# Gate products in halves of 64 rows, and other banks for two products of the first pass

### What is the reference?

```python
for t in range(2):                                   # L2: two rounds
    m_in = concatenate([hv[src], hv[dst], he], 1)
    a = segment_sum(m_in @ W_msg[t] + b_msg[t], dst)
    gi, gh = a @ W_ih[t] + b_ih[t], hv @ W_hh[t] + b_hh[t]
    i_r, i_z, i_n = split(gi, 3); h_r, h_z, h_n = split(gh, 3)
    r, z = sigmoid(i_r + h_r), sigmoid(i_z + h_z)
    n = tanh(i_n + r * h_n)
    hv = (1 - z) * n + z * hv
x = layernorm(x + L0(x)); x = layernorm(x + L1(x)) # L0: attention, L1: three SAGE layers
x = layernorm(x + hv);    x = layernorm(x + L3(x)) # L3: an MLP on edges, mean by node
```

### What does the change do?

In the first pass the wait for `rows_out4` and `rows_out5` (the copy out of PB) moves from gate r's product to gate z's; the last rows' product of edge tiles goes into PB instead of PA, and the wait for `row_normed` moves from the turning in of the next rows to behind their first centring, ahead of the variance, which writes PB. In d4 and d5 gates r and z of an edge tile come from four products of 64 rows: the weights of r and z stand side by side in 128 columns, once in each half of the partitions, and PA gets both gates of the lower half of the rows, PB those of the upper half. Four sigmoids of 64 partitions then bring them to R and Z. The block weights `ih_r` and `ih_z` are no longer loaded; `hh_rz` and `ih_rz` are.

```diff
--- before.py
+++ after.py
@@ -57,6 +57,8 @@
     gru = lambda r: [f"{s}{r}" for s in ("gate_r", "gate_z", "gate_n", "sig_r", "sig_z", "reset", "tanh",
                                          "diff", "scaled", "hidden")]
     src_row = ["row_product", "row_squared", "row_variance", "row_rstd", "row_normed"]
+    gru_in = lambda r: [f"{s}{r}" for s in ("gates_rz", "gate_n", "sig_low", "sig_r", "sig_z", "reset", "tanh",
+                                            "diff", "scaled", "hidden")]
     by_row = ["row_product", "row_centred", "row_squared", "row_variance", "row_rstd", "row_normed"]
     save = lambda l: [f"turned_out{l}", f"rows_out{l}"]
     chain = (["turned_in", "x_in"] + norm(0) + sage(0) + sage(1) + sage(2) + norm(4) + gru(0) + gru(1)
@@ -71,9 +73,9 @@
         ("d1", TE, ["turned_in", "mean"] + sage(0) + save(2)),
         ("d2", TE, ["turned_in", "mean"] + sage(1) + save(3)),
         ("d3", TE, ["turned_in", "mean"] + sage(2) + norm(4) + save(4)),
-        ("d4", TE, ["turned_in", "turned_edge", "times_degree", "message", "message_in", "reset_sum"] + gru(0)
+        ("d4", TE, ["turned_in", "turned_edge", "times_degree", "message", "message_in", "reset_sum"] + gru_in(0)
          + save(5)),
-        ("d5", TE, ["turned_in", "turned_edge", "times_degree", "message", "message_in", "reset_sum"] + gru(1)
+        ("d5", TE, ["turned_in", "turned_edge", "times_degree", "message", "message_in", "reset_sum"] + gru_in(1)
          + ["summed"] + norm(5) + save(6)),
         ("d6a", TE, ["turned_in", "src_in", "turned_edge", "edge_in", "end_state", "hidden_mm", "hidden_relu0",
                      "hidden_relu1", "message", "message_in"]),
@@ -207,7 +209,7 @@
 
         NT = 10
         names = (["wr0", "wr1", "wr2", "wfc", "wl0", "wl1", "wl2", "wn", "w1x", "w1e", "w2", "wres"]
-                 + [f"{n}{t}" for t in range(2) for n in ("msg_s", "msg_d", "msg_e", "ih_r", "ih_z", "ih_n",
+                 + [f"{n}{t}" for t in range(2) for n in ("msg_s", "msg_d", "msg_e", "ih_rz", "ih_n", "hh_rz",
                                                           "hh_r", "hh_z", "hh_n")])
         wraw = sb("wraw", [P, len(names), P])
         wat = {n: wraw[:, i, :] for i, n in enumerate(names)}
@@ -271,8 +273,11 @@
             load_block(f"msg_s{t}", m[0:2 * D, :].rearrange("(n k) f -> k n f", n=2))
             load_block(f"msg_e{t}", one(m[2 * D:, :]))
             load_block(f"msg_e{t}", one(a["L2_gnn_b_msg"][t:t + 1, :]), 4)
-            load_block(f"ih_r{t}", a["L2_gnn_W_ih"][t].rearrange("k (n f) -> k n f", n=3))
+            load_block(f"ih_n{t}", one(a["L2_gnn_W_ih"][t][:, 2 * D:]))
             load_block(f"hh_r{t}", a["L2_gnn_W_hh"][t].rearrange("k (n f) -> k n f", n=3))
+            for name, w in (("ih", a["L2_gnn_W_ih"][t]), ("hh", a["L2_gnn_W_hh"][t])):
+                for h in range(H):
+                    weight_loads.append((wraw[h * D:h * D + D, names.index(f"{name}_rz{t}"), :], w[:, 0:2 * D]))
         w3 = a["L3_gnn_W1"]
         for h in range(H):
             weight_loads += [(w3s[h * D:h * D + D, :], w3[0:D, :]), (w3d[h * D:h * D + D, :], w3[D:2 * D, :]),
@@ -451,7 +456,7 @@
             mm(PB[B][:, 0:NI], flip, raw_float, start=True, stop=True).then_inc(ids_turn, 1)
             pe.wait_ge(ids_turn, 3)
 
-            def row_product(ph, t, bs, order, pairs, waits):
+            def row_product(ph, t, bs, order, pairs, waits, bank=PA):
 
                 for b in bs:
                     for w in waits:
@@ -459,7 +464,7 @@
                     for q in range(Q):
                         for k, (st, w) in enumerate(pairs):
                             tokens = st[b][:, q * P:(q + 1) * P] if order == "any" else st[b][:, q::Q]
-                            last = mm(PA[b][:, q * P:(q + 1) * P], tokens, w, start=(k == 0), stop=(k == len(pairs) - 1))
+                            last = mm(bank[b][:, q * P:(q + 1) * P], tokens, w, start=(k == 0), stop=(k == len(pairs) - 1))
                     last.then_inc(sem_of(ph, "row_product"), per(ph))
 
             def turn_in(ph, t, b, src, bank, order, stage):
@@ -505,14 +510,22 @@
 
                     product(ph, t, bs, PB, [(wat["wres"], X)], "residual_mm", ["rstd1"])
 
-            def gates(ph, t, bs, r, st, waits, msg):
-                m = lambda g: [(wat[f"ih_{g}{r}"], MSG)] if msg else []
-                more = ["message_in"] if msg else []
-                product(ph, t, bs, PA, [(wat[f"hh_r{r}"], st)] + m("r"), f"gate_r{r}", waits + more)
-                product(ph, t, bs, PB, [(wat[f"hh_z{r}"], st)] + m("z"), f"gate_z{r}", [])
-
-                for b in bs:
-                    wait(pe, ph, f"sig_r{r}", t, b)
+            def gates(ph, t, bs, r, st, waits, msg, bank_waits=()):
+                if msg:
+                    for b in bs:
+                        for w in waits + ["message_in"]:
+                            wait(pe, ph, w, t, b)
+                        for k, (w, x) in enumerate(((wat[f"hh_rz{r}"], st), (wat[f"ih_rz{r}"], MSG))):
+                            for h, bank in enumerate((PA, PB)):
+                                half = slice(h * D, h * D + D)
+                                last = mm(bank[b][:, :], w[half, :], x[b][half, :], start=(k == 0), stop=(k == 1))
+                        last.then_inc(sem_of(ph, "gates_rz"), per(ph))
+                else:
+                    product(ph, t, bs, PA, [(wat[f"hh_r{r}"], st)], f"gate_r{r}", waits)
+                    product(ph, t, bs, PB, [(wat[f"hh_z{r}"], st)], f"gate_z{r}", bank_waits)
+
+                for b in bs:
+                    wait(pe, ph, f"sig_low{r}" if msg else f"sig_r{r}", t, b)
                     last = mm(PA[b][:, :], wat[f"hh_n{r}"], st[b][:, :], start=True, stop=True)
                     if msg:
                         wait(pe, ph, f"sig_z{r}", t, b)
@@ -526,12 +539,16 @@
                         turn_out(ph, t, bs, st, order, level, after)
                 for b in bs:
                     (wait_loaded if is_nodes(ph) else wait_gathered)(pe, ph, t, b)
-                    if not is_nodes(ph) and not (isinstance(t, int) and t + b < 2):
-                        wait_before(pe, ph, "row_normed", t, b, back=2)
                     turn_in(ph, t, b, rows, PB if is_nodes(ph) else PA, order, "turned_in")
                 if not is_nodes(ph):
                     yield
-                norm_of(ph, t, bs, 0, [(centre[:, :], X)], ["x_in"])
+                product(ph, t, bs, PA, [(centre[:, :], X)], "centred0", ["x_in"])
+                if not is_nodes(ph):
+
+                    for b in bs:
+                        if not (isinstance(t, int) and t + b < 2):
+                            wait_before(pe, ph, "row_normed", t, b, back=2)
+                variance(ph, t, bs, 0)
                 yield
                 out_of(1, X, "normed0")
                 sage_layer(ph, t, bs, 0, ["normed0"], False)
@@ -545,17 +562,17 @@
                 norm_of(ph, t, bs, 4, [(wc["wfc"], Y), (centre[:, :], X)], ["added2"])
                 yield
                 out_of(4, X, "normed4")
-                gates(ph, t, bs, 0, X, ["normed4"] + ["rows_out4"] * saving, False)
+                gates(ph, t, bs, 0, X, ["normed4"], False, ["rows_out4"] * saving)
                 yield
                 out_of(5, Y, "hidden0")
-                gates(ph, t, bs, 1, Y, ["hidden0"] + ["rows_out5"] * saving, False)
+                gates(ph, t, bs, 1, Y, ["hidden0"], False, ["rows_out5"] * saving)
                 yield
                 if is_nodes(ph):
                     norm_of(ph, t, bs, 5, [(centre[:, :], Y)], ["summed"])
                     yield
                     row_product(ph, t, bs, order, [(X, wc["wn"])], ["normed5"])
                 else:
-                    row_product(ph, t, bs, order, [(Y, centre[:, :])], ["summed"])
+                    row_product(ph, t, bs, order, [(Y, centre[:, :])], ["summed"], PB)
                     yield
                 yield
 
@@ -722,10 +739,23 @@
 
             def gates(ph, t, bs, r, msg):
                 need_tables(GATES)
-                per_tile(ph, t, bs, f"sig_r{r}", [f"gate_r{r}"],
-                         lambda b: fn(R[b][:, :], PA[b][:, :], ACT.Sigmoid, bias=gate_b[:, 2 * r:2 * r + 1]))
-                per_tile(ph, t, bs, f"sig_z{r}", [f"gate_z{r}"],
-                         lambda b: fn(Z[b][:, :], PB[b][:, :], ACT.Sigmoid, bias=gate_b[:, 2 * r + 1:2 * r + 2]))
+                def sigmoid(b, gate, h, bank):
+
+                    from_ = slice(gate * D, gate * D + D)
+                    return fn((R, Z)[gate][b][h * D:h * D + D, :], bank[b][from_, :], ACT.Sigmoid,
+                              bias=gate_b[from_, 2 * r + gate:2 * r + gate + 1])
+                if msg:
+                    for b in bs:
+                        wait(act, ph, f"gates_rz{r}", t, b)
+                        sigmoid(b, 0, 0, PA)
+                        sigmoid(b, 1, 0, PA).then_inc(sem_of(ph, "sig_low"), per(ph))
```

(13 more changed lines are left out.)

### What does the profiler show before the change?

One profiled execution on the slowest core, in us unless ns is written; L12 is line 12 of the kernel. 1 busy time (PEld: TensorE's weight loads), 2 busy tenths in 40 slices (PEclk: granted clock), 3 DMA queues, 4 the chain that ended last, 5 costly groups with the idle time before them and its releaser, 6 DMA issues.

```text
span 5062.9 us, 54139 instructions
## 1 busy us (share of the span) xinstructions
PE 3992.9 (79%) x11433; PEld 1896.2 (37%) x11433; DVE 3144.8 (62%) x4618; ACT 2668.3 (53%) x3962; POOL 2488.1 (49%) x2768
## 2 busy tenths in 40 slices
PE   4888888898777877776988879978887788788631
PEld 2434434443333333333434434434443334344431
DVE  3766766666777777765767767755565555555431
ACT  2666666666566665663545556644444444455300
POOL 5243243334777666306746746444414343177376
PEclk9999999999999989998999999999999899899865
DMA  4211111111222323218956635433323333144431
GB/s 57 49 58 47 52 56 46 56 46 42 73 73 67 78 53 77 72 33 112 159 100 160 156 103 157 146 82 91 103 80 87 81 104 95 51 108 110 133 103 43
DMA packets 615025, 430.46 MB, mean 85 GB/s; under 512 B 429039, under 2 KB 431769, under 8 KB 614839
## 3 DMA queue, kind: packets, MB, share of 16 engines
q1 hardware_dynamic: 462409, 360.73, 24.0%
q0 software_dynamic: 76800, 64.99, 8.0%
q10 hardware_dynamic: 75650, 3.08, 1.6%
HBM read 252.17 MB, written 180.01 MB: 85 GB/s over the span
## 4 chain that ended last, share of the span: by engine, by line
PE 56%; issue 13%; DVE 11%; POOL 9%; ACT 8%; SPq 1%; DMA 1%; ACTq 0%; POOLq 0%; DVEq 0%
PE PA L492 22%; PE PB L483 13%; PE PB L492 7%; POOL rows L1635 5%; PE PA L516 4%; POOL out L1707 3%; PE PA L462 2%; DVE R L1038 2%; PE PA L469 1%; PE PB L477 1%; ACT R L719 1%; ACT L710 1%; ACT R L721 1%; DVE Z L987 1%; ACT R L730 1%
## 5 line engine op out<-in xcount | busy, mean ns | idle before, releaser
L1635 POOL DMA_INDIRECT rows<-table,gi x1000 | 980.0, 980 | 383.0 <-issue 280.7
L483 PE MATMUL PB<-R,mean_block 128*128 128x512 f32 x1726 | 896.7, 635 | 128.4 <-ACT R L719 112.7
L719 ACT ACTIVATE R<-PA,bcent 128x512 f32<-128x512 f32 x863 | 582.1, 687 | 683.8 <-PE PA L492 668.1
L721 ACT ACTIVATE R<-PB,eps 128x512 f32<-128x512 f32 x863 | 593.2, 687 | 331.5 <-PE PB L483 331.5
L1635 POOL DMA_INDIRECT rows<-in_x,gi x600 | 596.4, 994 | 212.6 <-issue 170.7
L987 DVE SCALAR_TENSOR_TENSOR X<-PA,bcent,R 128x512 f32<-128x512 f32 x419 | 312.4, 750 | 561.4 <-ACT R L721 550.5
L492 PE MATMUL PA<-Y,wcentred 128*128 128x512 f32 x888 | 480.1, 642 | 116.3 <-DVE Y L1030 104.0
L483 PEld LDWEIGHTS PB<-R,mean_block 128*128 128x128 f32 x1726 | 291.3, 196 | 720.5 <-issue 544.6
L1038 DVE SCALAR_TENSOR_TENSOR R<-PA,bias,R 128x512 f32<-128x512 f32 x296 | 220.9, 750 | 498.3 <-PE PA L516 291.2
L987 DVE SCALAR_TENSOR_TENSOR Z<-PA,bcent,R 128x512 f32<-128x512 f32 x444 | 331.1, 746 | 286.4 <-ACT R L721 285.8
L1587 POOL COPY gi<-src_slot 128x8 int32 (+1 forms) x125 | 28.9, 232 | 803.3 <-PE PA L469 342.8
(11 more groups left out here) (248 smaller groups left out, 7025.1 us busy)
## 6 DMA issues: line engine op xcount, KB each, us to landing
SAME<-same_d SPq DMA_DIRECT2D x175, 256.5 KB
table<-rows_o SPq DMA_DIRECT2D x150, 256.0 KB
table<-rows_o SPq DMA_DIRECT2D x300, 128.0 KB
X<-state SPq DMA_DIRECT2D x150, 256.0 KB
DEG<-inv_degree_d SPq DMA_DIRECT2D x100, 256.0 KB
rows<-in_x SPq DMA_DIRECT2D x98, 256.0 KB, 4.0
out<-rows_o SPq DMA_DIRECT2D x98, 256.0 KB, 2.8
state<-X SPq DMA_DIRECT2D x75, 256.0 KB
```

The lines of the kernel that those rows point to most:

```text
L483: mm(PB[b][:, :], mean_block[:, :], R[b][:, :], start=True, stop=True)\
L719: lambda b: fn(R[b][:, :], PA[b][:, :], ACT.Square, bias=bcent[:, c:c + 1]))
L721: lambda b: fn(R[b][:, :], PB[b][:, :], ACT.Abs_reciprocal_sqrt, bias=eps[:, :]))
L1635: g.indirect_dma_start(to[b][:, c * D:c * D + D], None, from_, column_of(gi[b], 8 * k + j))\
```

### What were the times without the change?

| | before |
|---|---|
| median of 3 runs | 5079.65 us (5079.43 to 5080.19) |
| profiled execution | 5064.72 us, span 5062.9 us |
| TensorE (PE) busy | 3992.9 us, 79% |
| VectorE (DVE) busy | 3144.8 us, 62% |
| ScalarE (ACT) busy | 2668.3 us, 53% |
| GpSimd (POOL) busy | 2488.1 us, 49% |
| first pass, 75 to 1290 us | PE 1063.33, DVE 810.79, ACT 783.59 us busy; granted clock 0.96 |
| d4, about 3365 to 3885 us | PE 435.19, DVE 295.46, ACT 238.27 us busy; granted clock 0.91 |
| d5, about 3885 to 4420 us | PE 434.05, DVE 298.16, ACT 253.47 us busy; granted clock 0.93 |

### What happened to the run time?

The edit saved 1.8% of the run time.

| | before | after |
|---|---|---|
| median | 5079.54 us (5073.98 to 5080.19, 4 runs) | 4984.36 us (4980.74 to 4992.83, 4 runs) |
| ratio, 95% interval | | 0.9817 (0.9801 to 0.9833) |
| profiled execution | 5064.72 us, span 5062.9 us | 4980.74 us, span 4979.0 us |
| PE busy | 3992.9 us | 3919.7 us |
| DVE busy | 3144.8 us | 3140.6 us |

The kernel is 1.8% faster, 95 us by the medians; the forecast was 85 us, 4995 us. The profiled execution of before lies 15 us under its median, that of after 4 us, so the traces show 84 of the 95 us.

The account below looks back on a forecast made before the run. TensorE, busy in a fixed order, was taken to bound the first pass and d4, d5: 5079.65 - 38 - 14 - 45 + 2.4 = 4985 us, raised to 4995 us for returning waits; range 4960 to 5045 us.

Parts of the forecast that it names:

- Gate r's wait: First pass: gate r's product no longer waits for the copy emptying PB; TensorE's 38.0 us over 26 waits go.
- The other bank: First pass: turning in the next rows no longer waits for the last rows' scaling in PA; 14 us go.
- The later wait for X: First pass: TensorE's wait for X after the turning in of rows; nothing was counted for it.
- The gates of d4 and d5: d4, d5: overlapping 64-row products for gates r, z save 1.8 us a pair, 25 pairs, 45 us.
- the gain of a pair: d4, d5: eight sigmoids of about 0.62 us; gate n's last product ends near 8.5 us, not 10.3, saving 1.8 us.
- 67 us for 100 sigmoids: Slower case: no product overlap, sigmoids' 67 us on TensorE's path, half the first pass's gain; about 5120 us; slower 0.07.
- The start: Start of the kernel: eight more weight loads on two queues, about 0.6 us each, add 2.4 us.
- the reserve: Whole kernel: gains given back in waits for gathers, scans and a busy ScalarE; sum 4985 us raised to 4995 us.
- a half-height sigmoid costs as much as a full one: d4, d5: a sigmoid of 64 partitions still takes 0.69 us, as its time goes by columns.
- starts 0.11 us apart: d4, d5: 64-row products in both banks start 0.11 us apart, so eight take 4.3 us instead of 6.9.

### Why was the prediction right, and which terms were off?

The main cause of the gain is that TensorE, which runs through both stretches in a fixed order, lost 52.1 us of waits and slow products in the first pass and 34.1 us in d4 and d5 (1188.3 to 1136.2 and 1087.9 to 1053.8 us between the traces). Three kernels with one part of the change each show the same: with gate r's moved wait alone the first pass took 30.9 us less, with the other bank alone 18.9 us less, and with the halved products alone d4 and d5 took 33.4 us less. That makes 83 of the 84 us that the two traces differ by.

**Gate r's wait: forecast 38 us, measured 30.9.** With the wait for the copy out of PB moved to gate z's product alone, TensorE's waits for that copy fell from 38.0 to 1.8 us, as forecast. The step that failed is that nothing of it would come back: the first variance after the chain of gates waits for ScalarE's squares, twelve times 1.97 us in before and twelve times 2.56 us with this part alone, and the variance's waits grew from 28.9 to 36.6 us. The squares lie behind VectorE's and ScalarE's gate operations, which didn't get faster.

**The other bank: forecast 14 us, measured 18.9.** With the last rows' product in PB, the turning in of the next rows no longer waits for the last rows' scaling. With this changed alone its wait of 14.0 us is gone. The later wait for X, ScalarE's copy of the next rows, was held to be worth nothing; it grew by 5.3 us, and that at the variance by 1.6 us. What the forecast left out is that products next to the gap were slow ones: TensorE's own time in the first pass fell by 10.1 us (1041.64 to 1031.50). The row products behind one such gap show it (length; busy us of PE, PEld, DVE, ACT, POOL with their counts; granted clock, DMA share, GB/s), first in before, then the same ones with the bank changed alone:

```profile
535.50:540.00 4.50, 4.50 (x26) 4.50 (x27) 1.15 (x2) 1.20 (x3) 2.00 (x3) 0.62 0.35 124
525.96:528.80 2.84, 2.84 (x28) 2.84 (x27) 2.60 (x5) 2.06 (x5) 1.12 (x2) 1.00 0.00 0
```

The granted clock of these products is 0.62 behind the gap and 1.00 without it, and they take about 4.5 us instead of 2.8. In all that makes 14.0 - 5.3 - 1.6 + 10.1 = 17.2 us, near the 18.9.

Both together gave 52.1 us where 52 was the sum: two terms were off in opposite directions, so the agreement of the sum is partly luck. Between the traces of before and after it is 50.2 us of waits removed, 14.1 us of waits grown elsewhere and 15.3 us less TensorE time (1041.64 to 1026.35 us): 50.2 - 14.1 + 15.3 = 51.4 us.

**The gates of d4 and d5: forecast 45 us, measured 34.** The forecast had 25 pairs of tiles whose gates end 1.8 us earlier each. That the eight products overlap and that ScalarE then sets the end of a pair was right. The mis-sized term is the gain of a pair: a sigmoid in a row was put at 0.62 us and repeats every 0.70 us, so a pair ends after 8.87 us in the mean instead of the 8.5 forecast, where before it took 10.46 us (the forecast had 10.3). That is 1.59 us for each of 24 pairs, 38.2 us. And 25 tiles a round make 12 pairs and one single tile. For a single tile the change is a loss, as TensorE then waits 1.48 us for the first two sigmoids: in before its gates took 5.49 us (3804.61 to 3810.10), in after 6.00 us (3736.35 to 3742.35), 1.0 us for the two rounds. In before:

```profile
3804.61 1.02 PE L492 MATMUL PA<-X,wraw 128*128 128x512 f32 x2
...
3808.98 1.12 PE L519 MATMUL PB<-MSG,wraw 128*128 128x512 f32 x2
```

and in after:

```profile
3736.35 0.69 PE L521 MATMUL PA<-X,wraw 64*128 64x512 f32 x1
...
3739.81 1.12 PE L529 MATMUL PA<-X,wraw 128*128 128x512 f32 x2 [1.48 <-ACT Z L745]
3741.23 1.12 PE L532 MATMUL PB<-MSG,wraw 128*128 128x512 f32 x2 [0.29 <-ACT Z L745]
```

Two windows over d4 and d5, in the same columns as above, show the sum. In before:

```profile
3370.00:4457.90 1087.90, 888.76 (x2434) 425.01 (x2432) 612.55 (x859) 505.54 (x711) 397.02 (x443) 0.92 0.32 86
```

and in after:

```profile
3319.10:4372.90 1053.80, 832.95 (x2433) 377.24 (x2431) 612.42 (x859) 573.58 (x811) 396.42 (x445) 0.91 0.33 89
```

TensorE is busy 55.8 us less and ScalarE 68.0 us more (the forecast wrote 67 us for 100 sigmoids of 0.69 us, which make 69). The waits of TensorE in about that stretch of after (3289 to 4373 us) tell where the rest of TensorE's 55.8 us went:

```profile
PE PB L482 <- DVE Y L1087: 52.9, 12, 4.9
PE PB L488 <- ACT R L736: 41.3, 28, 3.0
PE PA L497 <- DVE Y L1092: 39.4, 12, 6.1
...
PE PB L474 <- ACT rows_o L780: 10.3, 9, 2.0
PE PB L532 <- ACT Z L745: 9.7, 35, 0.3
PE PA L529 <- ACT Z L745: 9.6, 26, 1.5
```

The last two rows are new, 19.3 us; in before (3340 to 4458 us) the other four read 52.9, 39.6, 39.3 and 9.0 us. These four grew by 3.1 us, so 55.8 - 19.3 - 3.1 = 33.4 us are left, near the 34.1 measured. By the pairs it is 38.2 - 1.0 - 3.1 = 34.1 us. With two sigmoids of 128 partitions a tile instead of four of 64, which leaves the gates' values mixed up, and all else as with the halved products alone, d4 and d5 took 38.0 us less (1016.5 against 1054.5). The split of the sigmoids therefore takes back about half of what the halved products could give.

**The start: forecast +2.4 us, measured +2.6** (TensorE's first variance from 82.5 to 85.1 us). One trace doesn't settle this size: with the same eight more weight loads the first variance came at 83.4 us with the halved products alone and at 83.8 us with two sigmoids, and without them at 81.6 us with gate r's moved wait alone and at 81.1 us with the other bank alone.

The forecast took 10 us off the gains for waits for gathers and scans and for a busy ScalarE. In d4 and d5 the wait at the line of the scans didn't grow (33.1 us before, 32.9 us after). The waits for ScalarE did grow, by 14.1 us in the first pass, where 15.3 us less of TensorE's own time made up for them, and by 19.3 us in d4 and d5. So the reserve was near the 11 us by which d4 and d5 fell short in amount, but only partly in kind, and that is luck too. The medians differ by 95 us and the traces by 84, as the execution that was profiled before lies 15 us under its median; nine more executions of before had a median of 5072.39 us.

That a half-height sigmoid costs as much as a full one, as the forecast had it, agrees with the traces of both kernels: 0.68 us for 64 partitions in after, 0.69 us for 128 in before. The Trainium skill, "ScalarE: Activation LUTs", section "What ACT_TABLE_LOAD costs", says that an ACTIVATE runs at one element per cycle and lane; by its formula 512 columns with a bias column take an estimated 0.71 us, and the trace has 0.68. The same section states that ACTIVATEs in a row overlap by about 93 ns; for the full-height sigmoids the trace agrees (two of 0.69 us take 1.27 us, so the second starts 0.58 us after the first, an overlap of 0.11 us), for these half-height ones it doesn't, and the measurement, 0.70 us apart, decides.

That the half products run at the same time is in the trace after, where those of PA and PB start at 3533.09 and 3533.10 us. The Trainium skill, "TensorE: Matmul & The Clock Gate", section "Part 3: Packing small matmuls — row/col tiling", says that products in different row groups run concurrently with starts about 4 ns apart; the trace, with 0.01 us, agrees. The forecast had taken starts 0.11 us apart from another stage and so 4.3 us for the eight products, which took 3.6; that mattered little, since ScalarE ends the pair.

### What carries over to other kernels?

Where one engine runs through a stretch in a fixed order, add up its waits before the change, but look also for the next wait on its way: with gate r's product freed from its wait alone, 7.7 of 36.2 us came back at the next one. A sum of waits also leaves out what the gaps do to the products next to them, here 10.1 us with the other bank alone. When a product is cut in row halves to run side by side, price what reads the result: here four half-height sigmoids in place of two took 38 us of the 71 us that d4 and d5 could have given. A layout in which both gates keep full height would be worth an estimated 38 us here; none that gives the right values was tried. And count single tiles apart from pairs: they lost by this change.

### What was not expected?

The half-height sigmoids don't overlap: they repeat every 0.70 us with 0.68 us of their own, where the full-height ones of the same function start 0.58 us apart. Both kinds read PSUM and a bias column; a change of bank or of output isn't what ends the overlap, as full-height ones that go from PA to R and from PB to Z still start 0.59 us apart (at 3582.60 and 3583.19 us in the kernel with two sigmoids a tile), and half-height ones don't overlap whether the next one reads the same bank (0.69 to 0.71 us apart) or the other one (0.71 us). What else about the half-height ones ends it was not tried.

A wait of TensorE can cost more than its length. Three windows of before, around its wait of 2.46 us that ends at 727.08 us in the first pass (columns as in the windows above), show one case:

```profile
725.00:727.00 2.00, 0.00 (x0) 0.00 (x0) 1.80 (x4) 1.41 (x5) 1.43 (x2) 0.92 0.14 24
727.08:730.30 3.22, 3.22 (x4) 1.34 (x5) 0.19 (x1) 1.03 (x2) 2.31 (x4) 0.53 0.68 212
732.30:734.20 1.90, 1.90 (x6) 0.58 (x4) 1.47 (x2) 1.37 (x2) 1.00 (x4) 1.00 0.18 31
```

Behind the gap the granted clock is 0.53, near the lower level of 1.2 GHz (0.50), and two products take 3.45 us instead of about 1.9; 5 us later it is 1.00 again. In after the products at the same place, from 701.15 us, have the full clock behind a wait of 2.74 us, but the wait of 2.56 us ahead of the variance at 689.43 us is followed by a slow stretch:

```profile
689.40:692.90 3.50, 3.46 (x4) 1.44 (x5) 2.82 (x5) 1.15 (x2) 0.00 (x0) 0.51 0.00 0
701.15:703.10 1.95, 1.95 (x4) 0.64 (x4) 0.20 (x1) 1.02 (x2) 1.35 (x2) 1.00 0.58 188
```

In after eleven of the variances behind the chain of gates take 3.59 to 3.65 us for their two products, in before two did. Over the first pass the variance's products so rose from 292.6 to 303.0 us, while the last rows' products and the turning in of the next rows, beside the wait that went, fell from 77.7 to 63.2 us. What a wait is worth thus depends on the waits near it, which no sum of single waits shows.
